# Narrow-head attention: stack reads spread over more steps, per-half waits, a longer lead of the maxima, and products of zeros ahead of the first maxima

### What does this kernel compute?

```python
q = hidden_states @ Wq + bq          # 32 heads of 8 features
k = hidden_states @ Wk + bk          # 8 heads, each shared by 4 query heads
v = hidden_states @ Wv + bv
scores = jnp.einsum('bhqd,bhkd->bhqk', q, k) * scale
attn = jax.nn.softmax(scores, axis=-1)
out = jnp.einsum('bhqk,bhkd->bhqd', attn, v)
return out.transpose(0, 2, 1, 3).reshape(B, S, 256) @ Wo + bo
```

### What does the change do?

The reads of part 1 of the next batch's stacks are followed by four steps of the side sequence each instead of two. A query read waits for the saved half that holds its two heads instead of for all saved parts. During the first batch one more maximum is issued after every eighth attend, so the lead grows from 48 to 64. The maxima issued before the first attend each begin with a 128 x 512 product of zeros into the same tile, which the maximum's product then adds to.

```diff
@@ prelude
-                    s.b, s.k_saved, s.saved, s.free, s.groups, s.count = b, saved[0], saved, stack_read.get(b - 2), groups, stacked[b % 2][part]
+                    s.b, s.k_saved, s.saved, s.free, s.groups, s.count = b, saved[0], saved[1 + r // 2], stack_read.get(b - 2), groups, stacked[b % 2][part]
                     s.r, s.pace = r, pace[0]
                     if part and b:
-                        yield
-                        yield
+                        for _ in range(4):
+                            yield
@@ maxima
-                        s.b, s.qt, s.g, s.t, s.r, s.use = b, qt, g, t, r, sring.take()
+                        s.b, s.qt, s.g, s.t, s.r, s.use, s.alone = b, qt, g, t, r, sring.take(), pace[0] is None
@@ small_attention, for n, _ in enumerate(attend(b, qt))
                     next(peaks, None)
                     if n % 2:
                         next(side, None)
+                    if b == 0 and n % 8 == 7:
+                        next(peaks, None)
@@ tensor_program
         elif s.kind == "maximum":
-            w.wait_ge(s.use.before, *s.ready)
+            w.wait_ge(s.use.before, A.zeroed, *s.ready)
             rows = cols(s.r * RT, ROWS)
+            if s.alone:
+                pe.matmul(s.use.ap, A.zero[:, 0:P], A.zero[:, :], start=True, stop=False)
             pe.matmul(s.use.ap, A.q_st[s.b % 2][rows, s.g, cols(s.t * P, P)], A.k_st[s.b % 2][rows, s.g, :],
-                      start=True, stop=True).then_inc(s.use.full[0].sem)
+                      start=not s.alone, stop=True).then_inc(s.use.full[0].sem)
@@ sync_program, small_stack
-            w.wait_ge(*s.saved)
+            w.wait_ge(s.saved)
```

### Where does the old version spend its time?

The page is one execution under the profiler, slowest core; times in us unless marked ns, Lnnn a source line. Parts: engine busy times, 40 slices in busy tenths (PEclk is TensorE's granted clock), DMA queues, the critical chain, the costliest instruction groups (busy, mean ns, idle before and its releaser), DMA issues. The chain is left out here.

```text
span 3800.9 us, 62895 instructions
## 1 busy us (share of the span) xinstructions
PE 3338.5 (88%) x21002; PEld 2188.1 (58%) x21002; DVE 2625.9 (69%) x8703; ACT 1937.7 (51%) x5275; POOL 993.0 (26%) x960
## 2 busy tenths in 40 slices
PE   6999999886995888897899999988799559999975
PEld 4666666654553433343566676665455337888853
DVE  6888888775443776783788888876444467777765
ACT  4667676653221265665576767655322115555531
POOL 3212121333443100011221212133344333222213
PEclk9999999997998698998899999999899769999986
DMA  3241300013754222301151400011555500000010
GB/s 125 74 141 48 120 1 1 31 47 115 157 89 105 61 52 56 65 7 42 49 166 49 140 29 1 1 37 56 178 106 89 137 1 15 1 15 4 1 33 23
DMA packets 202198, 234.63 MB, mean 62 GB/s; under 512 B 20630, under 2 KB 188504, under 8 KB 201048
## 3 DMA queue, kind: packets, MB, share of 16 engines
q1 hardware_dynamic: 170936, 190.48, 16.4%
q0 software_dynamic: 30944, 40.14, 6.3%
HBM read 98.13 MB, written 133.73 MB: 61 GB/s over the span
## 5 line engine op out<-in xcount | busy, mean ns | idle before, releaser
L1737 ACT ACTIVATE p_prob<-bank,p_small 128x256 f32<-128x256 f32 (+3 forms) x1280 | 647.2, 515 | 152.0 <-DVE p_small L1909 147.1
L1909 DVE CUSTOM_DVE_ANT_0 bank<-bank,p_mask 128x256 f32<-128x256 f32 (+3 forms) x1280 | 579.3, 490 | 145.0 <-PE bank L1480 98.0
L2257 POOL TENSOR_TENSOR p_tm<-p_rope_a,p_rope_b 128x512 f32<-128x512 f32 x192 | 246.6, 1284 | 1273.1 <-DVE p_rope_b L1889 1268.7
L1742 ACT ACTIVATE p_prT<-bank 128x512 f32<-128x512 f32 x752 | 427.7, 602 | 250.2 <-PE bank L1489 206.9
L1480 PE MATMUL bank<-p_k,p_q 64*128 64x256 f32 (+3 forms) x3840 | 530.5, 348 | 21.9 <-ACT p_prob L1737 18.4
L1489 PE MATMUL bank<-g_ident,p_prob 128*128 128x128 f32 x3008 | 449.9, 288 | 65.7 <-DVE p_prob L1918 25.0
L1489 PEld LDWEIGHTS bank<-g_ident,p_prob 128*128 128x128 f32 x3008 | 339.0, 144 | 163.7 <-issue 57.4
L1498 PE MATMUL bank<-p_prT,p_v 128*64 128x512 f32 (+1 forms) x1504 | 429.6, 616 | 1.6 <-issue 1.3
L1918 DVE TENSOR_SCALAR p_prob<-p_prob,p_small 128x256 f32<-128x256 f32 (+3 forms) x1280 | 412.9, 386 | 11.3
L1480 PEld LDWEIGHTS bank<-p_k,p_q 64*128 64x128 f32 (+1 forms) x3840 | 340.0, 189 | 126.4 <-issue 70.6
L1955 DVE TENSOR_REDUCE p_nmax<-bank 128x1 f32<-128x512 f32 x512 | 324.9, 684 | 97.5 <-PE bank L1539 92.0
(11 more groups left out here) (288 smaller groups left out, 6210.8 us busy)
## 6 DMA issues: line engine op xcount, KB each, us to landing
sorted<-p_blank SPq DMA_DIRECT2D x32, 2304.0 KB, 19.0
p_w<-in_L_ffn_w SPq DMA_DIRECT2D x96, 256.0 KB, 4.6
p_h_in<-sorted SPq DMA_DIRECT2D x158, 144.0 KB
p_k_st<-k_saved SPq DMA_DIRECT2D x16, 288.0 KB
p_q_st<-q_saved SPq DMA_DIRECT2D x16, 288.0 KB
g_stage<-in_L_ffn_wq SPq DMA_DIRECT2D x8, 512.0 KB, 4.5
g_stage<-in_L_ffn_wo SPq DMA_DIRECT2D x16, 256.0 KB, 4.9
g_res<-first_sum SPq DMA_DIRECT2D x8, 512.0 KB, 7.1
```

Source lines behind the costliest of these rows:

```text
L1737: act.activation(s.prob.ap[:, 0:s.o.w], s.use.ap[:, 0:s.o.w], ACT.Exp, bias=sm[:, 0, j:j + 1], scale=-1.0, accum_out=sm[:, 1, j:j + 1]).th ...
L1742: act.activation(s.prT.ap, s.use.ap, ACT.Copy).then_inc(s.use.free[0].sem)
L1909: dve.tensor_tensor_reduce(x, x, A.mask[:, A.mask.shape[1] - o.w:], -1.0, FAR, ALU.add, ALU.min, o.sm.ap[:, 0, h.j:h.j + 1]).then_inc(made)
```

### What were the times without the change?

| | us |
|---|---|
| median of 3 runs | 3809.43 |
| lowest, highest | 3803.53, 3810.49 |
| profiled execution, its own time | 3802.63 |
| its span | 3800.9 |
| TensorE busy | 3338.5 (88%) |
| VectorE busy | 2625.9 (69%) |
| ScalarE busy | 1937.7 (51%) |
| GpSimd busy | 993.0 (26%) |
| mean granted TensorE clock | 0.926 of full |

### What was predicted before the run?

The prediction took TensorE's pace, broken by three stops, to bound the narrow-head stage. Stops -14.7, clock behind them -15, first reads -1.5, extra maxima +5, zeros 0: -26, so 3784 us, range 3770 to 3801.

### Faster or slower?

Change in run time: +1.8%.

The changed kernel took 3872.5 us (median), the kernel before 3803.4 us in the same comparison: a ratio of 1.0182, with a 95% interval of 1.0163 to 1.0201. The change made it slower by some 69 us. The profiled execution took 3873.6 us, its span is 3871.9 us, its mean granted clock 0.911 (0.926 before).

A forecast was written before the change was run, and what follows sets the result against it.

The forecast's parts named there:

- the extra maxima of the first batch: First batch: 16 more reductions of 684 ns on VectorE, half where it is full, and broken row-group pairing; +5 us.
- The products of zeros: Lead before the first attend: slower maxima cost +4 us, scores starting at full clock return about 4; net 0.
- the pace: First maxima: a product of zeros would push 0.60 us each to an estimated 0.86 until the clock rises; +4 us.
- the clock, which was expected to rise after some 15 maxima: Lead: clock rises under the zeros perhaps after 15 maxima, so scores start at full clock, returning about 4 us.
- The stops: Narrow-head stage: TensorE's three waits at a batch's third pair of heads, until stored maxima land, all go; -14.7 and -15 us.
- each stop costs clock time behind it too: After each of three stops the granted clock drops to 0.50, costing some 5 us more each; -15 us.
- The earlier first reads: Stage start: first query reads begin on half of the store, shortening the one 7.6 us wait by an estimated 1.5.
- The strongest way to slower: Clock not rising under zeros (+12), broken pairing and full VectorE (+12), new stack waits; near 3825 us; slower 0.06.
- new waits for the stacks: Next batch's maxima, 16 earlier, wait for stacks read later, replacing the old stops with like ones.

### Why was the prediction wrong?

The forecast was 3784 us, faster by 26; the kernel became 69 us slower. Two terms of the sum, set at +5 and at 0, cost some 48 and 28 us.

**Main cause: the extra maxima of the first batch, priced at +5 us, cost about 48.** Kernels without the products of zeros took 1.0088 of the kernel before with the extra maxima and 0.9963 without them; the difference is 0.0125 x 3800 = 48 us. With the zeros in both kernels it is larger, 1.0182 against 1.0037, 55 us. The prediction saw 16 more reductions on VectorE and mentioned that the pairing of row groups breaks, but gave the break no price in the sum. Each attend and each maximum uses one of four row groups of TensorE, and two attends and two maxima with four different groups run at once: 0.73 us for the four at half clock. One extra maximum per eight attends shifts the sequence by one group each time; then one of the two maxima, or both, want a group that an attend beside them holds, and the four take 1.15 us. With the extra maxima at the same places but their row groups turned so that the four stay different, the first batch took 129.6 us instead of 173.9 and the kernel 3790 us instead of 3833, so of the 48 us some 44 are the order of the row groups.

The shift is wrong in three of four octets, 48 groups of four: 48 x (1.15 - 0.73) = 20 us of the 44, an estimate from those two durations. The rest is put down to the granted clock, which was 0.61 in that batch with the clash and 0.86 without it; what lowers it is not shown, for within the clashing batch it also stood at 1.00 for a while. TensorE was recorded as busy for 168.5 of the 173.9 us, so the busy share hid both. The page "TensorEngine Tiling (Array Packing)" of the Trainium skill, section "Key Properties", says that different tiles can execute in parallel; the trace agrees for different row groups, four starts within 0.01 us.

**The products of zeros, priced at net 0, cost some 28 us, or 36 beside the extra maxima.** The kernels without extra maxima took 1.0037 of the kernel before with the zeros and 0.9963 without them, which is 28 us; those with extra maxima 1.0182 and 1.0088, 36 us. The lead itself grew by 31 us either way. Two steps failed. The first is the pace, which was estimated at 0.86 us for a maximum with its product; it was 1.26. Two 512-column products of 128 rows elsewhere in the kernel before start 0.43 us apart at half clock, but here the steps alternate at 0.53 and 0.73 us: 0.40 us more than 2 x 0.43 for each of 48 pairs, 19 us. The same page and section of the Trainium skill say that a change of tiling mode drains the engine; the steps of 0.53 and 0.73 against 0.43 agree with it. The two products of a pair also differ in type, and the two effects were not tried apart; but four f32 products of 24 and 26 rows are followed by f32 value products of 128 rows after the same 0.73 us.

The second is the clock, which was expected to rise after some 15 maxima and to give back 4 us. It stayed at 0.50 through all 48, 61.3 us, and just as long with real weights instead of zeros. The page "TensorE: Matmul & The Clock Gate" of the Trainium skill, "Part 1: The HAM clock gate", says that activity releases the throttle. By the recorded busy time the trace does not agree: 60.1 busy of 61.3 us did not release it. The measurement decides here; what keeps the clock down in this lead was not tried apart.

**The stops: they went as forecast, but the forecast gain of 30 us for them and the clock behind them was too much.** In the changed kernel all three stops were gone. With the reads spread and the per-half waits alone they fell from 14.7 to 6.2 us; that kernel had the lowest median, 3783.9 against 3798.4 us, a gain of 14.5 us (its interval runs from 5 to 24). In the profiled executions the stage gained 24.5 us (507.4 to 482.9), of which 8.5 are the shorter stops; in the first three batches the clock rose from 0.88, 0.91 and 0.90 to 0.91, 0.97 and 0.97, which agrees with the prediction's step that each stop costs clock time behind it too. The lead of 64, in the order that keeps the pairing, removed the rest of the stops and yet shows no gain in all: 3790 us, with intervals that overlap. What it removed came back as another wait: TensorE waited 14.7 us instead of 8.1 for VectorE to split the maxima into two parts, and soon behind one such wait of 1.3 us the clock stood at 0.50 for 19 us. In these profiles the longer lead costs the first batch 13 us (129.6 against 116.4), against the 5 forecast, and the later batches give back only some 2 of them (the stage 493.6 against 482.9).

**The earlier first reads, priced at -1.5 us: a gain of some 0.6 us, which the first product of zeros hides.** From ScalarE's start on the last query tile to the first maximum there were 12.8 us before and 12.7 after. But in the changed kernel a product of zeros starts 0.54 us ahead of that maximum, so TensorE's work of the stage began after 12.2 us. In the profiled executions of the other variants it began after 11.4 to 12.2 us. Counted from the last store of queries, the fourth query read, the last that the first maxima wait for, was issued 1.6 us earlier than before (4.4 against 6.0 us behind that store), but a part of that was lost until it landed.

**The sum nearly closes.** Reads 0.9963; zeros + (1.0037 - 0.9963) = 0.0074; extra maxima + 0.0125: together 1.0162, just under what the change as a whole measured, 1.0163 to 1.0201. The strongest way to slower had named both real causes, the clock under the zeros and the broken pairing, but at 12 us each, and had set them aside with a chance of 0.06 for any slower outcome. Its third part, new waits for the stacks, does not show among TensorE's waits; the new waits were for VectorE, 12.4 us against 8.8 in the changed kernel.

### What carries over to other kernels?

Where small products run abreast in row groups, the sequence of the groups is part of the schedule: whoever inserts one product must ask which group its neighbours hold, and shift in multiples of the cycle or turn the order. Before filler products go in to raise TensorE's clock, try a few of them between the real ones and read the granted clock: here products of full height between products of one row group made the lead twice as long and raised nothing. A busy share of 100% in a stretch says neither that the products run abreast nor that the clock is up; compare the products per stretch with those of a good one.

### What did the runs show of the hardware that was not expected?

- Alternating a 128-row bf16 and a 24-row f32 product of 512 columns takes 1.26 us a pair at half clock, against 0.60 us for the 24-row product with its reduction alone, and 0.43 us from start to start of 128-row f32 products of the projection.
- A granted clock of 0.50 for 61 us at 60 us recorded busy, with zeros and with real data alike; and, with clashing row groups, a mean of 0.61 in a first batch in which TensorE was recorded busy 168.5 of 173.9 us. With the groups different the same products brought 0.86. Two attends and two maxima took 0.73 us with four different groups and 1.15 us with a group wanted twice.
- Three stops of 14.7 us in all shrank to 6.2 us by more steps between the large reads, and query reads that wait for half of the store alone. The small stores of maxima have to land beside these reads: at the first stop of the kernel before, four stores of 8 KB each took 9.2 us (median) from issue to landing beside reads of 288 KB each, and 1.8 us between 1400 and 1420 us, with no large read beside them.
